# A two-layer sequence kernel on eight cores: ternary weights by clip and round, first two blocks turned by TensorE, blocks 1 to 3 reordered

### Which function is being tuned?

```python
# x: (4, 8192, 1024) f32; N = 64 states; H = 4096 hidden
def attn(x):                                   # x is layer-normed
    u = einsum('bld,nd->bln', x, W_in)
    h[t] = h[t-1] * Abar + u[t] * Bbar         # scan along the sequence
    return einsum('bln,dn->bld', h * C_param, W_out)

def quant_weight(w):                           # ternary: -s, 0 or s
    s = clip(mean(abs(w)), 1e-5)
    return clip(round(w / s), -1, 1) * s

def quant_act(x):                              # 8 bits, one scale per token
    scale = 127 / clip(max(abs(x), -1), 1e-5)
    return clip(round(x * scale), -128, 127) / scale

def bitlinear(x, w): return einsum('bsi,oi->bso', quant_act(x), quant_weight(w))

x = x + attn(layernorm(x))
x = x + bitlinear(gelu(bitlinear(layernorm(x), w1)), w2)    # w1: 4096x1024, w2: 1024x4096
```

### What was edited?

- The ternary step. Before, ScalarE takes Sign(w + s/2) of a half tile and VectorE takes min of that and (w > s/2). After, with TU = 2^-9, a weight is scaled by TU/s, clipped to -TU..TU, and rounded by the write to float8; 1/TU goes into the output scale. Of the eight tiles, tiles 0 and 4 are done by two VectorE passes, the others by a ScalarE Relu (scale and bias, in place) and one VectorE pass over the whole tile.
- For blocks 0 and 1, `xn` and `k1b` are turned by eight matmuls against an identity into PSUM and copied out by VectorE or ScalarE, in place of four DMA transposes.
- The scan's coefficients (`zoh_b`, `winT`, `woct`) are made within the statistics loop, at its blocks 8, 12 and 16, not behind it.
- Other splits of the |w| sums, and another order of blocks 1 to 3: `mm2(1)`, `mmy(3)`, `mix(3)`, `tk1(3)` and `fin(0)` stand ahead of the loop, `hmax(1)` and `hquant(1)` earlier.

```diff
@@ SP
-            txn(0)
-            txn(1)
-            tk1(0)
-            tk1(1)
             tk2(0)
             txn(2)
+            tk2(1)
             tk1(2)
-            tk2(1)
             txn(3)
+            tk1(3)
             txn(4)
@@ ACT
-            def sign(j, dst):
-                s.activation(dst[j // 2][:, (j % 2) * 2048:(j % 2) * 2048 + 2048],
-                             wtile[j // 2][:, (j % 2) * 2048:(j % 2) * 2048 + 2048],
-                             AF.Sign, bias=thr, scale=1.0, saturate=False)
+            def floor_clip(which, w):
+                s.activation(wtile[w], wtile[w], AF.Relu, bias=tu, scale=cw)
+                s.drain().then_inc(S[f"sg{which}"], 1)
...
+            def k1evict(c):
+                s.wait_ge(S["pk1"], c + 1)
+                s.copy(k1T[c], pout.rearrange("p (k t) -> p k t", k=8)).then_inc(S["ek1"], 1)
...
             s.wait_ge(S["thr1"], 1)
-            s.wait_ge(S["winT"], 1)
-            s.wait_ge(S["x2"], 2)
-            for g in range(8):
-                for j in (2 * g, 2 * g + 1):
-                    sign(j, t1g)
-                    s.drain().then_inc(S["sg1"], 1)
-                if g >= 2:
-                    gelu(0, g - 2)
+            floor_clip(1, 1)
+            floor_clip(1, 2)
+            gelu(0, 0)
+            floor_clip(1, 3)
+            gelu(0, 1)
+            floor_clip(1, 5)
+            gelu(0, 2)
+            floor_clip(1, 6)
+            gelu(0, 3)
+            floor_clip(1, 7)
...
             s.wait_ge(S["thr2"], 1)
...
+            for w in (1, 2, 3, 5):
+                floor_clip(2, w)
+            xnorm(2)
+            floor_clip(2, 6)
+            hbf(2)
+            floor_clip(2, 7)
             xnorm(3)
@@ DVE
+                if c == 8:
+                    v.wait_ge(S["abar"], 1)
+                    zoh_b(col, 64, pcol[0:64, 1:2])
...
+            def ternary(which, w, dst):
+                D_()
+                if w in VE_TILES:
+                    v.tensor_scalar(wtile[w], wtile[w], cw, TU, op0=ALU.mult, op1=ALU.min); D_()
+                    v.tensor_scalar(dst[w], wtile[w], -TU, None, op0=ALU.max,
+                                    saturate=False).then_inc(S[f"q{which}"], 1)
+                else:
+                    v.wait_ge(S[f"sg{which}"], w - sum(i < w for i in VE_TILES) + 1)
+                    v.tensor_scalar(dst[w], wtile[w], 2 * TU, -TU, op0=ALU.min, op1=ALU.add,
+                                    saturate=False).then_inc(S[f"q{which}"], 1)
...
+            def xevict(c):
+                v.wait_ge(S["pxn"], c + 1)
+                v.tensor_copy(xnT_of(c), pout.rearrange("p (k t) -> p k t", k=8)).then_inc(S["exn"], 1)
...
             hquant(0)
-            absum(5, 0, 4096, wab2[:, 5:6], 2)
-            absum(6, 0, 4096, wab2[:, 6:7], 2)
+            absum(3, 0, 4096, wab2[:, 3:4], 2)
+            absum(4, 0, 4096, wab2[:, 4:5], 2)
+            for j in range(4):
+                hmax(1, j)
             absum(7, 2048, 4096, wab2[:, 8:9], 2)
...
-            for j in range(8):
-                ternary(2, j, t2g)
+            for w in range(5):
+                ternary(2, w, t2g)
             stats(2)
-            for j in range(8, 12):
-                ternary(2, j, t2g)
-            scan(2)
-            mix(2)
-            for j in range(12, 16):
-                ternary(2, j, t2g)
-            for j in range(4):
-                hmax(1, j)
             hquant(1)
             v.tensor_scalar(a2[1], a2[1], s2o, None, op0=ALU.mult)
+            ternary(2, 5, t2g)
+            scan(2)
+            ternary(2, 6, t2g)
+            ternary(2, 7, t2g)
+            fin(0)
+            mix(2)
             stats(3)
             scan(3)
             stats(4)
+            mix(3)
@@ PE
+            def turn(src, sem):
+                for k in range(8):
+                    m = t.matmul(pout[:, k * 128:(k + 1) * 128], src[:, k * 128:(k + 1) * 128], ident,
+                                 start=True, stop=True)
+                m.then_inc(S[sem], 1)
...
+            turn(xn_of(0), "pxn")
...
+            turn(xn_of(1), "pxn")
             mmu(0)
             mmu(1)
             mmy(0)
             mmy(1)
...
+            turn(k1b_of(0), "pk1")
...
+            turn(k1b_of(1), "pk1")
             total(1)
             mm1(0)
             mm1(1)
             total(2)
             mmu(2)
             mmy(2)
             mm2(0)
+            mm2(1)
             mmu(3)
+            mmy(3)
             for b in range(2, NCH + 1):
                 if chunks(0, b):
                     mm1(b)
                 if chunks(0, b + 2):
                     mmu(b + 2)
-                if chunks(0, b + 1):
+                if chunks(4, b + 1):
                     mmy(b + 1)
-                mm2(b - 1)
+                if b >= 3:
+                    mm2(b - 1)
```

More of the change, by code:

```diff
@@ L23 @@
 MAGIC = 1536.0
+TU = 2.0 ** -9
+VE_TILES = (0, 4)
 def build_nc():
@@ L63, in build_nc @@
     gscr = at(143, D, F32, 64)
+    ident = at(147, 128, BF16)
+    ident_f = at(148, 128)
     xbe = [at(150, D), at(154, D)]
@@ L107, in build_nc @@
     pcol = sb("pcol_s", 8)
-    sm = sb("sm", 96)
+    sm = sb("sm", 98)
     def s1(i, n=1):
@@ L122, in build_nc @@
     a2 = [s1(50 + i) for i in range(4)]
-    thr, nhalf, s1o, s2o, wsum, sbuf_s = [s1(54 + i) for i in range(6)]
+    cw, nhalf, s1o, s2o, wsum, sbuf_s = [s1(54 + i) for i in range(6)]
     dtc, mcol, g0, g1, h0 = [s1(60 + i) for i in range(5)]
@@ L127, in build_nc @@
     wab2 = s1(86, 9)
+    tu, rs = s1(95), s1(96)
     CN = ["expA", "Aneg", "lnab", "Abar", "am1", "mask", "d1", "den", "rden",
@@ L146, in build_nc @@
             + ["xe0", "xe1"] + [f"xl{i}" for i in range(3)] + [f"od{i}" for i in range(4)]
-            + [f"{n}{i}" for n in ("xT", "kT", "hT") for i in range(2)])
+            + [f"{n}{i}" for n in ("xT", "kT", "hT") for i in range(2)]
+            + ["id", "pxn", "exn", "pk1", "ek1"])
     with ExitStack() as ctx:
@@ L154, in chunks, with wait_xT, wait_kT @@
             return lo <= b < hi
+        def wait_xT(eng, c):
+            if c < 2:
+                eng.wait_ge(S["exn"], c + 1)
+            else:
+                eng.wait_ge(S[f"xT{c % 2}"], 16 * (c // 2))
+        def wait_kT(eng, c):
+            if c < 2:
+                eng.wait_ge(S["ek1"], c + 1)
+            else:
+                eng.wait_ge(S[f"kT{c % 2}"], 16 * (c // 2))
         def wait_xb(eng, c):
@@ L192, in tk2 @@
                 if c < 2:
-                    sp.wait_ge(S["q2"], 2 * (3 if c == 0 else 5))
+                    sp.wait_ge(S["q2"], 3 if c == 0 else 5)
                 else:
@@ L221, in _ @@
             g.memset(nhalf, -0.5)
+            g.memset(tu, TU)
+            g.iota(ident_f, pattern=[[-1, 128]], base=0, channel_multiplier=1,
+                   allow_small_or_imprecise_dtypes=True)
             g.drain().then_inc(S["gp"], 1)
@@ L255, in load @@
                 if c == 2:
-                    g.wait_ge(S["q2"], 2 * 2)
+                    g.wait_ge(S["q2"], 2)
                 elif c < 5:
-                    g.wait_ge(S["q2"], 2 * 7)
+                    g.wait_ge(S["q2"], 7)
                 else:
@@ L267, in _ @@
             for i in range(NWT):
-                g.wait_ge(S["q1"], 2 * i + 2)
+                g.wait_ge(S["q1"], i + 1)
                 g.dma_start(out=wtile[i], in_=dr["w2t"][i]).then_inc(S[f"w{i}"], 16)
@@ L271, in _ @@
             inv1(2)
-            inv2_(2)
             load(3)
             load(4)
+            inv2_(2)
             load(5)
@@ L277, in _ @@
             inv1(4)
+            inv2_(3)
             for b in range(2, NCH + 2):
@@ L331, in gelu @@
                         s.wait_ge(S["k1"], 2)
-                        s.wait_ge(S["kT0"], 16)
-                        s.wait_ge(S["u"], 2)
+                        s.wait_ge(S["ek1"], 2)
                     elif c == 2:
-                        s.wait_ge(S["q2"], 2 * 6)
+                        s.wait_ge(S["q2"], 6)
                     else:
@@ L346, in xnorm @@
                 else:
-                    s.wait_ge(S["q2"], 2 * 3)
-                    s.wait_ge(S[f"xT{c % 2}"], 16 * (c // 2))
+                    s.wait_ge(S["q2"], 3)
+                    if c >= 4:
+                        s.wait_ge(S[f"xT{c % 2}"], 16 * (c // 2 - 1))
                 s.activation(xn_of(c), xb_of(c), AF.Identity, bias=nb1[c % 2],
@@ L363, in _ @@
             hbf(1)
-            for i in range(2, 7):
-                absum(i, 4096, wab, "abs1", 1)
+            absum(2, 4096, wab, "abs1", 1)
+            absum(3, 4096, wab, "abs1", 1)
+            k1evict(0)
+            absum(4, 4096, wab, "abs1", 1)
+            k1evict(1)
+            absum(5, 4096, wab, "abs1", 1)
+            absum(6, 4096, wab, "abs1", 1)
             absum(7, 2048, wab, "abs1", 1)
             s.wait_ge(S["thr1"], 1)
-            s.wait_ge(S["winT"], 1)
-            s.wait_ge(S["x2"], 2)
-            for g in range(8):
```

(91 more changed lines are left out.)

### What does the profiler show before the change?

The page is one execution under the profiler, slowest core; times in us unless marked ns, Lnnn a source line. Parts: engine busy times, 40 slices in busy tenths (PEclk is TensorE's granted clock), DMA queues, the critical chain, the costliest instruction groups (busy, mean ns, idle before and its releaser), DMA issues.

```text
span 1183.7 us, 14265 instructions; the slowest of 8 cores (1181.4 to 1183.7 us)
## 1 busy us (share of the span) xinstructions
PE 1004.8 (85%) x4612; PEld 443.4 (37%) x4612; DVE 757.7 (64%) x1174; ACT 352.5 (30%) x451; POOL 117.9 (10%) x213
## 2 busy tenths in 40 slices
PE   6940056144999999999999999999999999999995
PEld 2310012011444444444444444444444444444442
DVE  6860698676666666666666666666666666666640
ACT  2340899740222222222222222222222222221110
POOL 2320010011101000000000000000000011000000
PEclk9985568666999999999999999999999999999998
DMA  9999088114344444443344443443444343432241
GB/s 278 328 342 270 18 289 279 41 31 98 74 92 97 92 97 92 102 95 90 89 94 93 90 89 89 89 90 90 89 89 89 90 90 89 90 89 63 63 84 51
DMA packets 216474, 136.01 MB, mean 115 GB/s; under 512 B 201680, under 2 KB 201808, under 8 KB 214352
## 3 DMA queue, kind: packets, MB, share of 16 engines
q1 hardware_dynamic: 205168, 69.03, 29.0%
q0 software_dynamic: 11232, 66.07, 16.7%
HBM read 67.96 MB, written 16.78 MB: 72 GB/s over the span
## 4 chain that ended last, share of the span: by engine, by line
PE 76%; DVE 6%; ACT 5%; DMA 4%; ACTq 3%; DVEq 2%; issue 2%; SPq 1%; POOL 0%; POOLq 0%
PE pout L697 36%; PE pm L663 36%; DMA BIG<-BIG 3%; ACT BIG L322 3%; ACT BIG L317 2%; PE pu L675 2%; ACTq L319 2%; DVE BIG L567 2%; DMA BIG<-xh 1%; DVE sm L445 1%; DVEq L446 1%; PE py L685 1%; ACTq L373 1%; PE py L686 1%; SPq L196 0%
## 5 line engine op out<-in xcount | busy, mean ns | idle before, releaser
L663 PE MATMUL pm<-BIG 128*128 128x512 fp8e4 x2048 | 460.2, 386 | 29.6 <-DVE BIG L567 21.5
L697 PE MATMUL pout<-BIG 128*128 128x512 fp8e4 x2048 | 451.1, 381 | 4.6 <-DVE BIG L567 3.1
L663 PEld LDWEIGHTS pm<-BIG 128*128 128x128 bf16 x2048 | 202.1, 99 | 282.2 <-issue 48.8
L521 DVE TENSOR_REDUCE sm<-BIG 128x1 f32<-128x1024 f32 x128 | 155.7, 1219 | 232.5 <-ACT BIG L338 232.5
L697 PEld LDWEIGHTS pout<-BIG 128*128 128x128 bf16 x2048 | 198.4, 98 | 255.2 <-issue 23.0
L338 ACT ACTIVATE BIG<-pm,sm 128x512 f32<-128x512 f32 x256 | 175.7, 687 | 377.6 <-PE pm L663 376.3
L675 PE MATMUL pu<-BIG,winTb 128*64 128x128 bf16 x256 | 21.9, 233 | 93.9 <-DMA BIG<-BIG 93.1
L356 ACT CAST hb_s<-h_s 64x128 bf16<-64x128 f32 x32 | 9.5, 298 | 309.1 <-DVEq L486 308.8
L567 DVE SCALAR_TENSOR_TENSOR BIG<-BIG,sm 128x2048 fp8e4<-128x2048 f32 x32 | 73.3, 2347 | 11.9 <-ACTq L395 7.8
L539 DVE TENSOR_SCALAR BIG<-BIG,sm 128x4096 f16<-128x4096 f32 x32 | 75.3, 2353 | 4.6
L252 POOL TENSOR_TENSOR sm<-sm 128x1 f32<-128x1 f32 x32 | 27.1, 848 | 484.2 <-DVE sm L501 484.2
(11 more groups left out here) (107 smaller groups left out, 487.3 us busy)
## 6 DMA issues: line engine op xcount, KB each, us to landing
BIG<-xh SPq DMA_DIRECT2D x32, 512.0 KB, 18.8
BIG<-w1t POOLq DMA_DIRECT2D x8, 2048.0 KB, 30.7
BIG<-w2t POOLq DMA_DIRECT2D x8, 2048.0 KB, 15.2
out<-BIG POOLq DMA_DIRECT2D x32, 512.0 KB, 6.6
BIG<-xo POOLq DMA_DIRECT2D x30, 512.0 KB, 3.9
BIG<-BIG SPq DMA_TRANSPOSE x96, 3.1
BIG<-xo SPq DMA_DIRECT2D x2, 512.0 KB, 31.9
BIG<-winT SPq DMA_DIRECT2D x1, 256.0 KB, 14.0
```

The source lines that it names most:

```text
L521: v.tensor_reduce(am4[:, j:j + 1], h_of(c)[:, j * 1024:(j + 1) * 1024], AX.X, ALU.max, apply_absolute_value=True)
L663: m = t.matmul(pm1[G % 3], k1T[c % 2][:, k, :], t1T[gi][:, k, :], start=(k == 0), stop=(k == 7))
L697: i = t.matmul(pout[:, d * 512:(d + 1) * 512], k2T[c % 2][:, m, :], t2T[m // 4][:, m % 4, d * 512:(d + 1) * 512], start=(m == 0), stop=(m ...
```

### What were the times without the change?

| | |
|---|---|
| time, median of 3 runs | 1185.67 us (1185.3 to 1186.9) |
| profiled execution | 1185.29 us, span 1183.7 us |
| TensorE matmul busy | 1004.8 us, 85% of the span |
| VectorE busy | 757.7 us, 64% |
| ScalarE busy | 352.5 us, 30% |
| chain that ended last, by engine | PE 76%, DVE 6%, ACT 5%, DMA 4% |

### What was expected?

The prediction took TensorE to bound the loop from 291 us on, with the chain of waits ahead deciding the gain: 53 us from an earlier loop start and 15 us from mm2(1), 1185.7 - 53 - 15 = 1117.7; said 1117 us, range 1100 to 1138.

### Faster or slower?

Faster: a run takes 3.3% less time than it did.

The kernel takes 1146.71 us (median of 4 runs, 1146.18 to 1147.09) against 1186.07 us for the kernel before in the same runs: a ratio of 0.9668, interval 0.9651 to 0.9684. It is faster by 39 us; the forecast was 69 us. In some executions the cores of one die run at a lower granted clock and the kernel takes longer; every time given here leaves these out.

What follows compares the result with a forecast made beforehand.

Steps and rivals of the forecast that it cites:

- First threshold (of w1) earlier by the turn: Ahead of the loop: with TensorE turning the blocks, |w1| sums follow the loads; threshold at about 121 us, 21 us earlier.
- The w2 load sets the second threshold (of w2): Ahead of the loop: the w2 load runs from 125 to 176 us, second threshold near 182 us instead of 214 us.
- A VectorE pass over a whole tile costs 2.35 us: Ternary step: one VectorE pass over a whole tile takes 2.35 us, where two half tiles took 4.7 us.
- mm2(0) ends with the last ternary pass: Behind the second threshold: last w2 tile and mm2(0)'s end near 212 us; mm1(2) starts near 238 instead of 291 us.
- mm2(1) leaves the loop for 15 us: Loop's start: mm2(1) runs under mix(2) and block 3's statistics, no longer behind mm1(2), saving another 15 us.
- The steady loop is untouched: From 291 us on: TensorE alternates 13.8 and 13.9 us products without gaps; the change leaves the loop's work alone.
- the three ways named for a slower end: Slow float8 passes, w1 loads held up 10 us, block 3's longer chain; together 1190 us, chance of slower 0.03.
- VectorE's slow float8 passes: Ternary step, a way to end slower: VectorE's float32 to float8 passes take twice 2.35 us.

### Why was the prediction right in direction and too large by 30 us?

The change made the kernel faster because work ahead of the TensorE-bound loop got shorter: 39.4 us by the medians. The main cause is the turn of the first two blocks by TensorE: with DMA transposes put back for them alone the kernel took 1167.07 us, 20.4 us more. A DMA transpose asked for during the 16 MB w1 load lands 32 us later, and the |w1| sums on ScalarE queue behind it. The other pieces, each put back alone: the old ternary step cost 10.5 us by medians (12.6 by ratios), block 1's second product back in the loop 10.0 us; the scan's coefficients back behind the statistics loop gained 5.3 us. Their sum, 20.4 + 10.5 + 10.0 - 5.3 = 35.6 us (37.7 with 12.6), falls 2 to 4 us short of the 39.4 us measured. Whether the pieces add up was not tried in pairs, and the smaller moves within the new order were not taken apart, so what makes up the rest stays open.

- **First threshold (of w1) earlier by the turn: right in mechanism, 7 us short.** The forecast took the w1 load to be over by 115 us, allowed 5 us for the coefficients that now stand within the statistics loop, and so left 1 us behind the load: 121 us. The first ternary pass started at 128.2 us (142.6 before). The last w1 tile landed at 122.0 us, 7 us later than before, and behind it came 6.2 us, not 1: VectorE's sum over half that tile, a wait of 1.5 us for ScalarE's last sum, the total on TensorE and the threshold itself. That tail is the term that was mis-sized, by 5 of the 7 us. The coefficients cost about what was allowed: with them behind the loop again the tile landed at 115.6 us, the first ternary pass started at 122.5 us, and the kernel took 1141.45 us, 5.3 us less. VectorE loses time to them, and TensorE's 1.8 us per block behind it leaves no room to catch up.
- **The w2 load sets the second threshold (of w2): right, 8 us more lost.** The load took about 52 us (50 forecast), but began some 9 us behind the first threshold instead of 4. The first tile takes two VectorE passes (4.7 us), then GpSimd spends 2.0 us on issuing it. Behind the load's end it took another 8 us, not 6: ScalarE's sums over late w2 tiles hold up the GELUs of block 1, whose maxima stand ahead of the last sum on VectorE. Second threshold: 197.0 us against 182 forecast and 214.2 before.
- **A VectorE pass over a whole tile costs 2.35 us: right.** It took 2.29 us for 4096 float32 elements per partition into float8, where the pass before, which read two tensors, took 2.35 us for 2048. The Trainium skill ("VectorE: DVE Perf Modes", the section on mode 2x_2P) says that a float32 pass with one tensor operand in SBUF gets twice the rate of one with two; the trace agrees, 0.56 against 1.15 ns per element. The gain came mostly in the second stage, since the w2 load covers most of the first: with the old step put back the second threshold fell 1.7 us later in the median of the eight cores, and the loop's first product 77.6 instead of 67.7 us behind it.
- **mm2(0) ends with the last ternary pass: this step failed, and was worth the most.** The forecast let block 0's second product, mm2(0), follow the w2 tiles, as its semaphores allow, and put the loop's first product, mm1(2), 56 us behind the second threshold; it came 67.7 us behind. TensorE's queue is in order, and mmu(2), block 2's small product, stands ahead of mm2(0). Its input is turned by DMA behind a normalisation that waits for statistics queued behind five tiles' ternary passes, so TensorE stood idle for 27.6 us, to 223.7 us. With mm2(0) put first (and block 2's scan behind the last ternary pass) it started at 212.9 us, when the transpose of its own input had landed; the distance was 57.6 us and the kernel took 1134.74 us, 12.0 us less, of which 1.9 us are an earlier second threshold in that execution. That 57.6 us lies so near the 56 us forecast is in part luck: mm2(0) ended 35 us behind the threshold, not 30, and mm1(2) started 22 us after that, not 26. The failing was to read what mm2(0) waits for, and not what stands ahead of it. The trace of the kernel before shows the same wait ahead of the same product, 35 us long:

```profile
248.51 1.03 PE L675 MATMUL pu<-BIG,winTb 128*64 128x128 bf16 x8 [34.97 <-DMA BIG<-BIG]
```

- **mm2(1) leaves the loop for 15 us: mis-sized by 3 to 5 us.** The mechanism held: with block 1's second product, mm2(1), back in the loop TensorE idled for 17.75 us in its place, and the loop started at 263.1 us, hardly earlier than the 264.7 us after the change. The stretch from mm1(2) to mm2(2) got 12.0 us shorter by the change, and the kernel lost 10.0 us without it. With mm2(1) gone, block 3's first product follows mm1(2) directly, and its last eight matmuls wait 1.7 us for a GELU: it took 15.8 us where it took 13.8 before.
- **The steady loop is untouched: right.** From mm2(2) to the end it is 846.5 us in both profiled executions.

The profiled execution lost 7.2 us against the forecast by the first threshold, 7.8 us more by the second, 11.7 us more by the loop's start and 3.0 us at mm2(1): together the forecast's whole error of 29.7 us. Of the three ways named for a slower end, VectorE's slow float8 passes did not come. The coefficients did hold up the w1 loads, whose first was asked for at 67.2 us with them in the statistics loop and at 58.2 us without, 9 us for the 10 named; but the load's end came only 6.4 us later, and the kernel lost 5.3 us by it. And mm1(2), which stands behind block 3's small products in TensorE's queue, started 5.3 us after mm2(1) had ended; what that wait costs was not tried.

### What carries over to other kernels?

When a queue is reordered, walk the in-order queue of the engine that bounds the next stage and ask of each entry when its inputs are ready, not only of the one that the sum needs: a small product with a late input held up 64 matmuls and cost some 10 us. A gain in one of two like stages counts in full only where no load covers it, and a piece moved "out of the way" into a loop paced by its neighbours is not free. A small transfer on the critical path that is asked for during a bulk load is worth a few matmuls to avoid.

### What did the runs show of the hardware that was not expected?

**The cores now drift apart.** Spans of the eight cores ran from 1181.4 to 1183.7 us before, and after the change from 1135.9 to 1145.3 us; the slowest core counts, and over the four runs after the change it was core 0, 5, 3 and 5. VectorE's reciprocal at the second threshold falls between 188.9 and 196.5 us on the eight cores, that at the first between 123.2 and 127.0 us. From the first threshold to the second the cores took 65.3 to 69.5 us, where before they took 71.0 to 71.7 us; so about half of the spread arises around the w2 load, which before the change was not what the second threshold waited for. Cores 0 and 1 lie furthest apart (196.5 and 188.9 us). The Trainium skill ("HBM Reference", section Specifications (TRN2)) says that the two cores of a pair share a memory domain's bandwidth; that this sharing makes the difference was not tried.

**TensorE's clock behind an idle stretch.** Busy time and granted clock in stretches of the kernel after (us; PE, PEld, DVE, ACT, POOL busy with counts; PEclk; DMA share; GB/s):

```profile
197.00:227.00 30.00, 1.75 (x10) 0.95 (x10) 26.43 (x24) 21.39 (x8) 2.84 (x3) 0.50 0.39 84
227.00:244.00 17.00, 16.86 (x65) 6.86 (x64) 3.43 (x3) 2.85 (x1) 1.13 (x2) 0.83 0.28 83
244.00:262.00 18.00, 14.24 (x69) 6.48 (x70) 9.44 (x18) 1.24 (x1) 2.22 (x4) 1.00 0.25 60
```

TensorE worked 1.75 of 30 us at the lower of its two levels, 1.2 GHz (0.50). mm2(0) behind it started at that level (0.50 from 227 to 230 us, 1.00 from 233 us on), had 0.83 in the mean and took 16.6 us, where mm2(1), 64 matmuls of the same shape, took 13.97 us at 2.4 GHz next: 2.7 us, on top of the idle time.
